# First routing weights through PSUM, eight expert weight sets, the last block later: a transformer block on one core

## The edit

Twice as many weight sets are held (`WS = 8`), so `BEGINNING` is 24 steps of blocks 0 to 2 and then eight of block 3; sets 4 to 7 are loaded at steps 5, 7, 9 and 11. The routing weights of steps 0 and 1 are spread by PE straight into PSUM (a matmul of one column of `comb`, broadcast, with the identity), and DVE reads them there. The instructions of the last block's chain (divide, projection, layer norm, routing) are placed at other steps on each engine, its softmax powers are computed by Pool (e to the power of the shifted logit) where ACT's Exp did it, and the expert bias is added by two fp32r matmuls per block, of cut halves, in steps 40 to 43, where one fp32 matmul per block stood near the end of `BEGINNING`.

```diff
-WS = 4
+WS = 8
+        bank_c = [bank_s[1], bank_x]
+        LAST_COMB = 18
+        BY_PE = 2
+        SETS_AT = (5, 7, 9, 11)
 # SyncE
         def bring_comb(sp, e, s, k, n):
-            wait(sp, gc_ok, (s - NCB + 1) * ICH)
+            if s >= NCB + BY_PE:
+                sp.wait_ge(gc_ok, (s - NCB + 1) * ICH)
...
             for k, (p, n) in enumerate(BEGINNING):
-                if k == NCB:
+                if k < BY_PE:
+                    continue
+                if k == 10:
+                    sp.wait_ge(b2_cut, 2)
+                    sp.dma_start(b2_parts[E:2 * E, :]...b2_low...)
+                    sp.wait_ge(comb_cut, 2)
+                    store_comb_parts(sp, 0, 0, KT)
+                    store_comb_parts(sp, KT, 0, BT)
+                if k == 13:
                     sp.wait_ge(o_tr, NSTEP)
-                    sp.dma_start(comb_e[:, 0:(NBLK - 1) * TB], ...)
+                    sp.wait_ge(parts_out, 64)
+                    bring_comb_parts(sp, slice(0, (NBLK - 1) * TB))
+                if k == LAST_COMB + 3:
+                    sp.wait_ge(combT_ok, 2)
+                    store_comb(sp, comb_rows, combT, KT + BT, BT * E, BT, comb_out)
+                if k == LAST_COMB + 5:
+                    sp.wait_ge(comb_cut, 4)
+                    store_comb_parts(sp, KT + BT, BT * E, BT)
                 if k == BEGINNING.index((0, NBLK - 1)):
-                    sp.wait_ge(combT_ok, 2)
-                    store_comb(sp, KT + BT, BT * E, BT)
                     sp.wait_ge(comb_out, 48)
                 bring_comb(sp, p, k, k, n)
+                if k in SETS_AT:
+                    sp.wait_ge(score_mm, NSTEP * UNITS)
+                    q = 4 + SETS_AT.index(k)
+                    load_weights(sp, q, q, 0)
...
             for k, (p, n) in enumerate(REGULAR):
-                bring_comb(sp, E - WS + p, (E - WS) * NBLK + k, k, n)
+                bring_comb(sp, WS + p, WS * NBLK + k, k, n)
+                if k < WS:
+                    load_weights(sp, WS + k, k, BEGINNING.index((k, NBLK - 1)) + 1)
 # Pool
+            cut_comb(0, slice(0, P), slice(0, B))      # high and low halves of combT, two passes
+            r = slice((NBLK - 1) * BT, NBLK * BT)
+            pool.wait_ge(lmax_ok, 4)
+            pool.tensor_tensor(ext[:, r, 0:E], e_base..., shifted[:, r, :], ALU.pow).then_inc(rexp_ok, 1)
+            cut_comb(1, slice(P // 2, P), slice(1, 2))
 # ACT, at step k of BEGINNING
                 gelus(p, k, k, p, n)
+                if k == 2:
+                    out_projection(NBLK - 1)
+                if k == 6:
+                    modulate_h2(NBLK - 1)
+                if k == 9:
+                    high_half(NBLK - 1)
+                high_parts(k, k)
                 if k == 0:
                     act.wait_ge(pv_mm, NSTEP * KT)
                     act.copy(oT[:, :], bank_o[:, :]).then_inc(oT_ok, 1)
-                    out_projection(NBLK - 1)
-                if k == 4:
-                    modulate_h2(NBLK - 1)
-                if k == 5:
-                    high_half(NBLK - 1)
-                high_parts(k, k)
-                if k == 6:
-                    route_exp(1)
-                if k == 9:
+                if k == LAST_COMB:
                     act.wait_ge(comb_tr, 2)
                     ...
                     act.copy(combT[:, 1, :], bank_t[1][:, P:2 * P]).then_inc(combT_ok, 1)
 # DVE
             weigh(0)
+            high_half(1)
+            low_half(1)
             dve.wait_ge(comb_tr, 1)
             dve.tensor_copy(combT[:, :, :], ...)
-            for n in (1, 2):
-                high_half(n)
-                low_half(n)
-            divide(NSTEP - 1, attn_at(NSTEP - 1))
+            high_half(2)
+            low_half(2)
             def weigh_units(s, k, turn):
-                dve.wait_ge(cb_in[k % NCB], (turn + 1) * 16)
+                if s < BY_PE:
+                    dve.wait_ge(cb_mm, s + 1)
+                    weights = bank_c[s]
+                else:
+                    dve.wait_ge(cb_in[k % NCB], (turn + (k % NCB >= BY_PE)) * 16)
+                    weights = cb[k % NCB][:, :]
...
                 weigh_units(k, k, k // NCB)
+                if k == 1:
+                    divide(NSTEP - 1, attn_at(NSTEP - 1))
                 low_parts(k, k)
-                if k == 0:
+                if k == 2:
                     add_rows(NBLK - 1)
+                if k == 3:
                     statistics2(NBLK - 1)
-                if k == 1:
-                    normalise2(NBLK - 1)
+                if k == 4:
+                    normalise2(NBLK - 1, range(0, BT // 2))
                 if k == 5:
+                    normalise2(NBLK - 1, range(BT // 2, BT))
+                if k == 8:
+                    route(1)
+                if k == 14:
+                    choose(1)
+                if k == 15:
+                    weigh(1)
+                if k == 19:
                     low_half(NBLK - 1)
-                    route(1)
-                if k == 7:
-                    choose(1)
-                    weigh(1)
 # PE
             def turn_attention(n):
+                if n == NBLK - 1:
+                    pe.wait_ge(gc_ok, BY_PE * ICH)
+            def spread_weights(k):
+                p, n = BEGINNING[k]
+                for t in range(BT):
+                    mm = pe.matmul(bank_c[k][:, t * P:(t + 1) * P], comb[:, n * BT + t, p:p + 1].broadcast_to([P, P]), id_f[:, :],
+                                   start=True, stop=True)
+                mm.then_inc(cb_mm, 1)
             def add_bias(n):
-                pe.wait_ge(comb_back, 16 if n in GROUPS[0] else 32)
-                pe.matmul(bank_y[n], b2_sb[:, :], comb_e[:, n * TB:(n + 1) * TB], ...)
+                pe.wait_ge(comb_back, 96)
+                pe.matmul(bank_y[n], b2_parts[:, :], comb_hi[:, cols], ...)
+                pe.matmul(bank_y[n], b2_parts[0:E, :], comb_lo[:, cols], ...)
             early_hidden(0)
             turn_weights(0)
+            pe.wait_ge(exp_ok, NSTEP * UNITS)
+            spread_weights(0)
             for g in (KT - 2, KT - 1):
                 products(NSTEP - 1, (NSTEP - 1) % NBUF, (NSTEP - 1) % NBUF, g)
             pe.wait_ge(combT_ok, 1)
+            pe.wait_ge(h2lo_ok, 2)
+            early_hidden(1)
+            spread_weights(1)
+            early_sum(0)
+            turn_sums(NSTEP - 1)
             pe.wait_ge(h2lo_ok, NBLK - 1)
-            early_hidden(1)
-            turn_sums(NSTEP - 1)
+            early_hidden(2)
+            early_sum(1)
             pe.wait_ge(attn_early, NSTEP - 2)
             pe.wait_ge(attn_ok, 2)
             turn_attention(NBLK - 1)
+            early_hidden(3)
             out_product(NBLK - 1)
-            early_sum(0)
-            for k in range(2, LAST + 1):
-                if k == 4:
-                    turn_normalised(NBLK - 1)
-                if k == 6:
+            early_sum(2)
+            for k in range(4, LAST + 1):
+                if k == 8:
                     router(NBLK - 1)
-                if k == 10:
+                if k == LAST_COMB - 1:
                     turn_weights(1)
                 ...
                 early_hidden(k)
+                if k == 6:
+                    turn_normalised(NBLK - 1)
                 ...
                 early_sum(k - 1)
-                if k == LAST - 2:
-                    for n in GROUPS[0]:
-                        add_bias(n)
-            add_bias(NBLK - 1)
             for i in range(1, E // WS):
                 for k in range(LAST + 1):
                     ...
+                    if WS <= k < WS + NBLK:
+                        ...
+                        add_bias(k - WS)
```

More of the change, by code:

```diff
@@ L10 @@
+import math
 from contextlib import ExitStack
@@ L102, in block_program @@
         comb_rows = nc.dram_tensor("comb_rows", [E, B * T], F32, kind="Internal").ap()
+        comb_hi_rows = nc.dram_tensor("comb_hi_rows", [E, B * T], F32, kind="Internal").ap()
+        comb_lo_rows = nc.dram_tensor("comb_lo_rows", [E, B * T], F32, kind="Internal").ap()
         high_rows = nc.dram_tensor("high_rows", [E, P, 2 * I], F32, kind="Internal").ap()
@@ L162, in block_program @@
         combT = sb("combT", [P, B, P])
+        combT_hi = sb("combT_hi", [P, B, P], F32R)
+        combT_lo = sb("combT_lo", [P, B, P], F32R)
+        e_base = sb("e_base", [P, BT * E])
         b2_sb = sb("b2_sb", [E, C])
+        b2_parts = sb("b2_parts", [2 * E, C], F32R)
+        b2_low = sb("b2_low", [E, C], F32R)
         raw_w = sb("raw_w", [P, 2, I])
@@ L192, in block_program @@
         Vs = [sba(f"Vs{i}", [P, KT, HG, VW]) for i in range(NBUF)]
-        oT = sba("oT", [P, TB])
         with ExitStack() as cutting:
@@ L197, in block_program @@
         prob = sba("prob", [P, RING, TB])
+        oT = sba("oT", [P, TB])
         passing.close()
@@ L205, in block_program @@
         g_hi = sb("g_hi", [P, 2, ICH, TB], F32R)
+        yT = sb("yT", [P, 2, TB])
```

(129 more changed lines are left out.)

## The computation

```python
h = layernorm(x) * (1 + ca) + sa
x = x + ga * attention(h)                     # 16 heads of 8, 2 batches of 1024 tokens
h = layernorm(x) * (1 + cb) + sb
probs = softmax(h @ router_w + router_b)      # 16 experts
topw, topi = top_k(probs, 4); topw /= sum(topw)
combine[token, expert] = topw where chosen, else 0
for e in range(16):                           # every expert on every token
    acc += (gelu(h @ w1[e] + b1[e]) @ w2[e] + b2[e]) * combine[:, e]
x = x + gb * acc
```

## Where the time went without the edit

| | |
|---|---|
| the profiled execution's own time / its span | 577.17 us / 575.4 us |
| granted TensorE clock, mean | 0.994 |
| busy over the span: PE, DVE, ACT, POOL | 94%, 91%, 82%, 27% |
| 465 to 500 us (steady expert steps): PE, DVE, ACT busy | 35.00, 33.44, 33.13 of 35.00 us |
| 375 to 390 us: PE, DVE, ACT busy | 11.79, 11.92, 7.89 of 15.00 us |
| 405 to 420 us: PE, DVE, ACT busy | 12.80, 13.88, 11.44 of 15.00 us |
| 435 to 450 us: PE, DVE, ACT busy | 13.42, 11.83, 11.10 of 15.00 us |
| one DVE pass of step, 128x512 (L1211, L1219) | 691, 690 ns |
| Pool power on 128x16 (L697), on 128x4 (L743) | 2,915 ns, 1,020 ns (median) |
| cb from DRAM, issue to landing | 3.4 us (median) |

### Its profile

One profiled execution on the slowest core, in us unless ns is written; L12 is line 12 of the kernel. 1 busy time (PEld: TensorE's weight loads), 2 busy tenths in 40 slices (PEclk: granted clock), 3 DMA queues, 4 the chain that ended last, 5 costly groups with the idle time before them and its releaser, 6 DMA issues.

```text
span 575.4 us, 11672 instructions
## 1 busy us (share of the span) xinstructions
PE 539.7 (94%) x4143; PEld 267.2 (46%) x4143; DVE 525.7 (91%) x752; ACT 472.9 (82%) x829; POOL 155.3 (27%) x206
## 2 busy tenths in 40 slices
PE   4869999999999999999999999879798999999996
PEld 3436522222222222222222234358576888888884
DVE  7989999999999999999999977678876999999996
ACT  2540499999999999999999986848776999999995
POOL 2586104431467134422442342000000000000000
PEclk9979999999999999999999999999999999999999
DMA  6179332344234422443244160032036455454322
GB/s 209 49 191 319 79 99 51 78 113 106 64 57 113 112 72 43 111 113 87 50 92 113 58 222 19 6 119 90 22 128 209 140 155 146 138 153 146 104 78 73
DMA packets 52962, 62.25 MB, mean 108 GB/s; under 512 B 7277, under 2 KB 34685, under 8 KB 52905
## 3 DMA queue, kind: packets, MB, share of 16 engines
q1 hardware_dynamic: 50456, 58.37, 37.9%
q10 hardware_dynamic: 2448, 3.15, 1.5%
HBM read 45.46 MB, written 15.99 MB: 107 GB/s over the span
## 4 chain that ended last, share of the span: by engine, by line
PE 62%; DVE 20%; ACT 10%; issue 3%; DMA 3%; POOL 1%; SPq 1%; ACTq 0%; POOLq 0%; DVEq 0%
PE bank_o L1331 25%; PE bank_e L1313 13%; DVE g_sb L1211 12%; PE bank_m L1303 9%; ACT g_hi L917 6%; DVE g_lo L1219 6%; PE bank_e L1385 2%; PE bank_o L1340 2%; ACT oT L845 1%; DMA cb<-comb_rows 1%; PE bank_m L1494 1%; PE bank_m L1496 1%; PE bank_e L1507 1%; PE bank_m L1495 1%; PE bank_e L1504 1%
## 5 line engine op out<-in xcount | busy, mean ns | idle before, releaser
L1035 DVE TENSOR_REDUCE neg_max<-bank_m 128x1 f32<-128x1024 f32 x256 | 295.3, 1216 | 6.4 <-PE bank_m L1303 3.2
L838 ACT ACTIVATE prob<-bank_e 128x512 f32<-128x512 f32 x480 | 259.1, 596 | 34.3 <-PE bank_e L1313 28.3
L1331 PE MATMUL bank_o<-prob,Vs 128*32 128x256 f32 (+1 forms) x1968 | 158.1, 399 | 0.8
L1303 PE MATMUL bank_m<-Ks,Qs 48*128 48x512 bf16 x512 | 126.7, 383 | 5.8 <-DMA Ks<-k_rows 3.8
L1313 PE MATMUL bank_e<-Qs,Ks 50*128 50x512 bf16 x480 | 125.7, 384 | 0.3 <-ACT prob L838 0.3
L1211 DVE TENSOR_TENSOR g_sb<-g_sb,cb 128x512 f32<-128x512 f32 x128 | 83.1, 691 | 13.2 <-ACT g_sb L908 5.7
L917 ACT CAST g_hi<-g_sb 128x512 fp32r<-128x512 f32 x128 | 78.4, 623 | 20.0 <-DVE g_sb L1211 14.1
L908 ACT ACTIVATE g_sb<-bank_m,bias 128x512 f32<-128x512 f32 x128 | 85.8, 688 | 4.5 <-PE bank_m L1496 4.5
L1219 DVE TENSOR_TENSOR g_lo<-g_sb,g_hi 128x512 fp32r<-128x512 f32 x128 | 83.0, 690 | 5.8 <-ACT g_hi L917 0.7
L1331 PEld LDWEIGHTS bank_o<-prob,Vs 128*32 128x32 f32 x1968 | 40.8, 108 | 96.8 <-ACT prob L838 81.8
L1313 PEld LDWEIGHTS bank_e<-Qs,Ks 50*128 50x128 bf16 x480 | 26.9, 93 | 99.3 <-ACT prob L838 97.1
(11 more groups left out here) (171 smaller groups left out, 522.8 us busy)
## 6 DMA issues: line engine op xcount, KB each, us to landing
cb<-comb_rows SPq DMA_DIRECT2D x64, 256.0 KB, 3.4
Qs<-q_rows SPq DMA_DIRECT2D x32, 192.0 KB, 4.1
Ks<-k_rows SPq DMA_DIRECT2D x31, 192.0 KB, 4.4
raw_w<-in_w SPq DMA_DIRECT2D x32, 128.0 KB, 2.6
high_rows<-high_w SPq DMA_DIRECT2D x16, 256.0 KB, 2.1
low_rows<-low_w SPq DMA_DIRECT2D x16, 256.0 KB, 2.6
w_hi<-high_rows SPq DMA_DIRECT2D x16, 256.0 KB, 2.7
w_lo<-low_rows SPq DMA_DIRECT2D x16, 256.0 KB, 3.0
```

Of the source, the lines that this page charges most:

```text
L838: act.activation(prob[:, at:at + wide, :], bank_e[:, bank * TB:(bank + wide) * TB].rearrange("p (a t) -> p a t", t=TB), ACT.Exp, scale=flo ...
L1035: dve.tensor_reduce(neg_max[q][:, r:r + 1], bank_m[r % 2][:, :], AX.X, ALU.max, negate=True).then_inc(max_ok, 1)
L1303: mm = pe.matmul(bank_m[r % 2][:, half * TB:(half + 1) * TB], Qs[q][rows, hh, t * P:(t + 1) * P], Ks[q][rows, hh, :], start=True, stop=True)
L1331: mm = pe.matmul(bank_o[hh * VW:(hh + 1) * VW, cols], Vs[p][:, half * (KT // 2) + at, hh, :], prob[:, (phase * UNITS + u) % RING, cols], s ...
```

## A guess before measuring

It took PE and DVE as both full at 2.72 us a step, the end set by where the 64 steps begin and their holes; 3 + 10.8 - 2 = 12 us less gave 567.5 us, range 564 to 573.

## Measured

The kernel now needs 1.1% less time.

The changed kernel takes 571.47 us (median of four runs, 571.17 to 571.71) against 579.09 us before: a ratio of 0.9885, 95% interval 0.9853 to 0.9918, 7.6 us less. Run again later on another chip it took 570.53 us against 577.47: 0.9864 (0.9815 to 0.9913), 6.9 us less.

A forecast was written before the change was run, and what follows sets the result against it.

The forecast's parts named there:

- The step that failed: Later holes on DVE after attention: 2.95, 2.73, 4.07 and 1.0 us, 10.8 us in all, were all to go.
- The wait behind the tables: DVE waits 2.95 us while ACT loads tables for the softmax and back; the whole wait was to go.
- 10.5 us for Pool's power: Last block's softmax: 64 elements on Pool take about 10.5 us, from 2.9 for 16; six steps, 16 us, are there.
- The wait for `cb`: DVE waits 4.07 us for cb of the last block; it was to go, as that block comes twelve steps later.
- The bias: DVE waits 2.73 us behind the fp32 bias matmuls, to go; eight matmuls of 0.23 us on PE replace them.
- The small waits: Small holes on DVE after the beginning, 1.0 us together, were all to go.
- The beginning: First weights spread into PSUM let DVE start step 0 near 373.2 us instead of 378.32, 5 us earlier.
- Its net of 3 us: At the start, 5 us earlier on DVE, with the 0.6 us divide moved and about 1.5 us of new waits.
- The 1.5 us of new waits in steps 0 to 3: The ordered chain of ACT gelu, PE turn and ACT copy leaves about 1.5 us of new waits there.
- the 2 us put down for work added on PE: Eight bias matmuls of 0.23 us and eight small ones add about 2 us on PE.
- The way to slower: Eight steps after step 32: weight sets beside cb take 4.85 us against 2.72, 17 us in all, 584 us; slower 0.06.

## Looking back

### Why the prediction was right in its direction and too large in its size

The forecast was 567.5 us in a range of 564 to 573, 12 us less than before. It became 571.47 us, 7.6 us less.

**The main cause.** Once attention ends, PE sets the end: twelve matmuls of 0.227 us make 2.72 us for each of 64 steps. Before, PE stood idle for 9.3 us in eight holes among them, after for 2.9 us in three. The 6.4 us between are most of the gain: from the first hidden layer to the last sum the stage went from 199.59 to 192.87 us in the executions without a fall of the clock. Two parts were shown to be needed. With the first two steps' weights taken through DRAM again the kernel took 576.89 us where the kernel before took 577.15, and nothing measurable was left: PE waited 4.51 us for its first sum, and within that wait its clock fell to half, for 6.8 us. With ACT's Exp put back it took 575.06 us, and PE's hole of 2.23 us behind two table loads of 1.28 us was back.

**The step that failed: the sum counted waits of DVE.** It took 10.8 us of them as time to be won. They were worth less wherever PE was not idle for as long:

- *The wait behind the tables, 2.95 us on DVE.* PE was idle for 2.23 us, and putting Exp back made the stage 2.57 us longer. Right in kind, a little large. The estimate of 10.5 us for Pool's power was good as well: Pool was busy for 10.93 us with it, in the six steps that were there for it.
- *The wait for `cb`, 4.07 us on DVE.* The forecast laid it to the last block's trip through DRAM. It was the order in SyncE's queue: the request for step 16 stood behind three weight sets. With that order alone changed in the kernel before, the stage became 2.57 us shorter, 2.1 of them where this wait had stood, and the time 1.1 us (0.9982, interval 0.9948 to 1.0015; 2.1 us between the runs whose mean clock was above 0.985). PE had been idle for 1.58 us.
- *The bias, 2.73 us on DVE.* This term went wrong the most. DVE was waiting there because PE was at work on the bias, so it was no hole that could be closed, only work that could be made less. The forecast took eight matmuls at 0.23 us for it, 1.84 us. They cost 0.89 us a pair, and with them left out the stage is 3.56 us shorter. So only about 0.5 us was won from it: PE was busy for 4.1 us with the fp32 bias matmuls before (1.98, 1.02 and 1.12 us in the rows below), and spends 3.6 us on the pairs after.
- *The small waits, 1.0 us on DVE.* No run took them alone.

The bias matmuls of the kernel before, from PE's timeline:

```profile
423.66 1.98 PE L1483 MATMUL bank_e<-comb_e,b_sb 16*128 16x512 f32 x4
425.48 1.02 PE L1483 MATMUL bank_o<-comb_e,b_sb 16*128 16x512 f32 x2
...
432.13 1.12 PE L1483 MATMUL bank_e<-comb_e,b_sb 16*128 16x512 f32 x2
```

The price of the bias pair can be read from PE's timeline after (start, us):

```profile
493.55 0.39 PE L1602 MATMUL bank_e<-g_hi,w_lo 128*128 128x512 f32 x1
493.78 0.39 PE L1604 MATMUL bank_e<-g_lo,w_hi 128*128 128x512 f32 x1
494.10 0.50 PE L1580 MATMUL bank_e<-comb_hi,b_parts 32*128 32x512 f32 x1
494.44 0.40 PE L1581 MATMUL bank_e<-comb_lo,b_parts 16*128 16x512 f32 x1
494.76 0.50 PE L1591 MATMUL bank_m<-h_hi,w_hi 128*128 128x512 f32 x1
495.10 0.39 PE L1592 MATMUL bank_m<-h_lo,w_hi 128*128 128x512 f32 x1
```

Neighbours with 128 rows start 0.23 us apart; from the last of those to the second behind the pair the steps are 0.32, 0.34, 0.32 and 0.34 us. Four intervals with 0.1 us too much make 0.4 us a pair. The Trainium skill, page "TensorEngine Tiling (Array Packing)", section "Key Properties", says that a change of tiling mode drains the engine; by that rule a change between the full form and a small one would leave a gap, and the trace agrees where 128 rows give way to 32 (0.32 us) and 16 to 128 (0.32 us). The two steps of 0.34 us lie elsewhere: one between the two small matmuls, one between two of 128 rows. A step of 0.32 us also stands behind four turns of 128 rows (377.51 to 377.83 us), where no small matmul is near. No run tried the pair with 128 rows, so that the form is the reason for the 0.4 us is not shown.

**A new hole.** The turn of the last block's normalised tiles now waits 2.14 us in PE's queue, as the second half of the tiles follows a step later. The forecast had no such term. With all four tiles normalised at once the stage was 1.2 us shorter. The median was the same share of before (570.33 us; 0.9864 for either kernel), but two of its four runs, at a mean clock of 0.994, took 569.0 us where the changed kernel took 570.5 at 0.993 and 0.994 on another chip. So the hole accounts for 1.2 to 1.5 us of the 4 that are missing.

**The beginning was forecast well.** Step 0 on DVE was to begin near 373.2 us and began at 372.16, in an execution that entered the stage 0.83 us earlier than the one before (368.83 against 369.66). Its net of 3 us agrees with the 2.96 us by which PE's first sum came later when the weights went through DRAM. The 1.5 us of new waits in steps 0 to 3 became 3.0 us (1.14, 0.54 and 1.35 on DVE). One term was far too small: of the 2 us put down for work added on PE the bias was to take 1.84, which leaves under 0.2 us for spreading the first weights. That took 1.8 us (370.55 to 371.53 and 374.88 to 375.69 us); the 2.96 us are net of it.

**The way to slower did not come.** The forecast named eight steps with a weight set of 512 KB beside 256 KB of `cb`. No wait for `cb` is left on DVE, and over 465 to 500 us the DMA engines moved 211 GB/s where they had moved 145 before. A row of the windows after (busy us of PE, PEld, DVE, ACT, POOL; clock, DMA share, GB/s):

```profile
405.00:420.00 15.00, 15.00 (x67) 12.37 (x67) 14.47 (x26) 13.75 (x24) 10.93 (x1) 1.00 0.41 130
...
465.00:500.00 35.00, 35.00 (x152) 27.96 (x151) 31.98 (x50) 31.53 (x49) 1.40 (x2) 1.00 0.64 211
```

The first of these rows is also the one with Pool's 10.93 us.

In sum: 3 us at the beginning, 2.6 us for the tables and 2.1 us for the queue make 7.7; the new hole takes 1.2 of it and the bias gives about 0.5, which leaves 7.0, beside 6.72 us between the stages. The parts were measured on different kernels, and one is not among them: the hole of 1.45 us at 410.52 us, behind 2.2 us in which DVE chose the last block's experts (406.95 to 409.13), went when that choice was moved from step 7 to step 14. The waits of DVE do not show it, as DVE was busy there, and no run put the choice back alone. So that the sum comes this near is in part luck.

Of the tables, the Trainium skill, page "ScalarE: Activation LUTs", section "What ACT_TABLE_LOAD costs", puts a load at about 1,283 ns and, with a drain, a switch at about 2.66 us. The load agrees with the 1.28 us here. By the page's switch the way to Exp and back would take 5.3 us, an estimate; in the run with Exp on ACT it took 2.87 us with the pass between (408.36 to 411.23 us), so here the measured time decides.

### What to carry to other kernels

Where two engines are both nearly full, value a wait by the idle time of the engine that sets the end: a wait of the other one that is spent on the first one's work is no hole, and a removed wait is worth what the first was idle and a little more (2.6 us for 2.23 idle, 2.1 for 1.58). A wait for a DMA is to be read in the queue that issued it, for the request may stand behind others that wait. Work that is moved onto the full engine is to be priced with its own shape, as a pair of matmuls of 32 and 16 rows among those of 128 cost 0.89 us and not twice 0.23.

### What the runs showed of the hardware that was not expected

With the first weights through DRAM the clock fell to half some 2 us into a hole of 4.51 us on PE and stayed there for 6.8 us, 4.4 of them behind the hole, so that the hole cost 5.1 us of stage where the first sum was late by 3.0. All ten runs of that kernel had a mean clock of 0.985 to 0.988, and the four of the changed kernel on the later chip 0.993 or 0.994. A hole of 2.14 us was followed by half clock for 3.4 us in one profile and by none in another of the same kernel, and in the run with Exp on ACT it was the hole of 2.23 us that was, and the 2.14 us ahead of it was not. With the layer norm in one piece, half clock for 3.4 us stood ahead of the stage in the profiled run, where the longest hole of PE in the 10 us before was 0.65 us.
